# TensorE's attention steps as one straight line, in a fused cross-attention and expert kernel

## What was changed

TensorE's attention steps are written by a new function that has no loop: all 140 steps stand one behind the other. Every batch number in them is a plain number, so every wait (`after`) is on a constant and not on a sum with a turn's register. The work, its order and its semaphores are the same. VectorE, ScalarE, GpSimd and SyncE still call `for_all_steps`, and TensorE's two later stages too.

```diff
+def for_all_in_line(batches, depth, step, unroll=2):
+
+    for i in range(batches + depth):
+        step(Batch(0, i, batches, unroll))
...
-            for_all_steps(pe, BATCHES, LEAD + 4, step, 8)
+            for_all_in_line(BATCHES, LEAD + 4, step, 8)
```

## What the kernel has to compute

```python
def xattn(q, k, v, ...):              # q = layernorm(x), k = v = ctx
    wq = (q @ wq_w.T + wq_b).reshape(b, t, H, DH)      # wk, wv alike
    scores = einsum('bthd,bshd->bhts', wq, wk) / sqrt(DH)
    attn = einsum('bhts,bshd->bthd', softmax(scores), wv).reshape(b, t, d)
    return attn @ wo_w.T + wo_b

def ffn(x, ...):                      # on layernorm(x)
    expert_values, expert_indices = top_k(sigmoid(x @ gate_w + gate_b), k=2)
    expert_values = expert_values / sum(expert_values)
    all_outputs = (silu(x @ experts_wg) * (x @ experts_wu)) @ experts_wd
    return x + mlp(x, shared) + sum(expert_values * selected outputs)

x = x + xattn(layernorm(x), ctx, ctx)
x = x + ffn(layernorm(x))
```

## Baseline

| | before |
|---|---|
| median of 3 runs | 2020.99 us |
| profiled execution: its time, its span | 2025.77 us, 2023.9 us |
| TensorE busy (matmuls) | 1811.9 us, 90% of the span |
| VectorE busy | 1565.9 us, 77% |
| ScalarE busy | 1041.4 us, 51% |
| GpSimd busy | 925.0 us, 46% |
| chain that ended last | PE 60%, issue 18%, POOL 10%, DVE 7% |

### Profiler output for the unedited kernel

The page is one execution under the profiler, slowest core; times in us unless marked ns, Lnnn a source line. Parts: engine busy times, 40 slices in busy tenths (PEclk is TensorE's granted clock), DMA queues, the critical chain, the costliest instruction groups (busy, mean ns, idle before and its releaser), DMA issues.

```text
span 2023.9 us, 67238 instructions
## 1 busy us (share of the span) xinstructions
PE 1811.9 (90%) x17573; PEld 1284.6 (63%) x17574; DVE 1565.9 (77%) x6269; ACT 1041.4 (51%) x2593; POOL 925.0 (46%) x1507
## 2 busy tenths in 40 slices
PE   6999999999999999999999689999999997777776
PEld 3666666666666666666666467777777774444444
DVE  4898898898889889888998765666666666777777
ACT  2555565565556556555665423333333336666665
POOL 2354455454545455445555575000000007888887
PEclk8999999999999999999999989999999999999999
DMA  6765665665566566656665634444444445666666
GB/s 189 194 188 169 176 179 165 177 182 169 165 172 178 164 177 184 170 164 177 179 189 149 205 120 142 145 143 143 145 145 145 143 148 167 194 196 198 196 197 180
DMA packets 255129, 344.51 MB, mean 170 GB/s; under 512 B 36387, under 2 KB 222116, under 8 KB 246692
## 3 DMA queue, kind: packets, MB, share of 16 engines
q1 hardware_dynamic: 191140, 238.53, 41.4%
q0 software_dynamic: 24576, 67.14, 11.7%
q10 hardware_dynamic: 39168, 35.67, 5.1%
HBM read 194.40 MB, written 146.80 MB: 169 GB/s over the span
## 4 chain that ended last, share of the span: by engine, by line
PE 60%; issue 18%; POOL 10%; DVE 7%; DMA 2%; ACT 1%; POOLq 1%; DVEq 0%; ACTq 0%; SPq 0%
PE b L1043 30%; PE ps_s L1043 19%; POOL q_room L568 6%; DVE neg_max L767 4%; PE ps_s L1212 3%; PE b L1121 2%; POOL gather_row L554 1%; PE b L1224 1%; POOL expert_in L492 1%; PE b L1085 1%; ACT qk_hi L633 1%; PE ps_s L1116 1%; PE b L1107 1%; PE b L1112 1%; DMA expert_in<-xn,slot_int 1%
## 5 line engine op out<-in xcount | busy, mean ns | idle before, releaser
L767 DVE TENSOR_REDUCE neg_max<-ps_s 128x8 f32<-128x1024 f32 x256 | 300.3, 1214 | 39.6 <-PE ps_s L1043 39.6
L479 POOL TENSOR_TENSOR mv<-ve,minus_half 128x1 f32<-128x1 f32 x256 | 142.9, 558 | 406.1 <-DVE ve L737 406.1
L492 POOL DMA_INDIRECT expert_in<-xn,slot_int x256 | 259.1, 1012 | 77.4 <-issue 77.0
L1043 PE MATMUL ps_s<-eg_sb,v_room 128*128 x1088 | 284.5, 384 | 1.3 <-DVE v_room L989 0.8
L590 ACT ACTIVATE probs<-ps_s 128x1024 f32<-128x1024 f32 x256 | 248.1, 1021 | 70.3 <-PE ps_s L1043 70.3
L568 POOL DMA_INDIRECT q_room<-expert_out,gather_row x256 | 253.4, 990 | 59.6 <-issue 41.2
L554 POOL COPY gather_row<-out_row 128x2 uint32 (+1 forms) x128 | 29.6, 231 | 432.4 <-DMA expert_out<-k_room 431.8
L982 DVE COPY v_room<-b 128x128 f32<-128x128 f32 x272 | 79.3, 292 | 172.9 <-PE b L1224 172.7
L578 ACT ACTIVATE v_room<-ps_s 128x256 f32<-128x256 f32 x272 | 104.6, 385 | 203.2 <-PE ps_s L1212 201.4
L1043 PEld LDWEIGHTS ps_s<-eg_sb,v_room 128*128 128x128 f32 x1088 | 185.8, 191 | 23.7 <-issue 9.5
L1043 PE MATMUL b<-ed_sb,v_room 128*128 x544 | 165.7, 387 | 0.1
(11 more groups left out here) (167 smaller groups left out, 4126.2 us busy)
## 6 DMA issues: line engine op xcount, KB each, us to landing
v_room<-expert_in SPq DMA_DIRECT2D x272, 128.0 KB, 2.1
expert_out<-k_room ACTq DMA_DIRECT2D x272, 128.0 KB, 1.7
k_room<-halves SPq DMA_DIRECT2D x128, 256.0 KB, 4.1
q_room<-halves SPq DMA_DIRECT2D x128, 256.0 KB
halves<-qk_hi SPq DMA_DIRECT2D x192, 128.0 KB, 1.8
x_sb<-in_x SPq DMA_DIRECT2D x128, 128.0 KB, 2.7
c_t<-in_ctx_t SPq DMA_DIRECT2D x32, 512.0 KB, 4.5
halves<-qk_lo SPq DMA_DIRECT2D x128, 128.0 KB, 1.8
```

The lines of the kernel that those rows point to most:

```text
L479: g.tensor_tensor(target[b.slot][:, 2:3], source[b.slot][:], minus_half[:], ALU.pow).then_inc(done, 1)
L492: g.indirect_dma_start(xs_dram[:, :], bass.IndirectOffsetOnAxis(ap=slot_int[b.slot4][:, k:k + 1], axis=0), xn2[b.slot4][:], None).then_inc ...
L767: v.tensor_reduce(neg_max[s.slot][:, pair:pair + 2, :], ps_s[:, pair:pair + 2, :].rearrange("p r (c t) -> p r c t", c=HC), axis=AX.X, op=A ...
L1043: return t.matmul(dst, left, right, start=first, stop=last, skip_group_check=shared)
```

## On the chip

The edit cost 0.66% of the run time.

The kernel became slower, by 0.66%. After the change the median is 2035.05 us (2029.78 to 2038.42, 7 runs), and beside it, on the same chip, the kernel before has 2020.99 us (2018.64 to 2025.25, 7 runs). The ratio is 1.0066, with a 95% interval of 1.005 to 1.0081.

A forecast was written before the change was run, and what follows sets the result against it. In attention TensorE was taken as the bound, with VectorE close behind. A saving of 13 x (2.84 - 1.5 + 0.8) = 28 us, rounded down to 25 us, gave 1996 us, range 1966 to 2018 us.

The forecast's parts named there:

- TensorE's gaps of 2.84 us ahead of its scores: In attention, TensorE's pauses with nothing to wait for, read as its loop's edge: ten in 700 us, 28.4 us together.
- an edge of its own: VectorE's pause between turns of its kept loop, forecast to come out as a wait at the transposition of the maxima.
- 2.42 us of idle time: VectorE's time between a turn's last work and its next reduction; its hidden edge could be anything up to 2.4 us.
- no slack: In an ordinary attention step TensorE was said to wait already 0.35 us for the maxima.
- waits on constants: In TensorE's attention steps, constant waits by themselves should bring nothing, since the rest of the turn runs without gaps.
- the size of VectorE's edge: VectorE's pause between attention turns, taken as about 1.5 us, to be subtracted from TensorE's 2.84 us.
- 13 turns: The attention loop was counted as 13 turns, each with an edge costing up to 4.46 us, about 58 us at most.
- Half of the clock's share: Of 1.62 us per edge, lost by matmuls behind TensorE's gap to a lower clock, 0.8 us was to come back.
- an edge of 2.4 us with a clock that still falls: Case for VectorE's attention edge: 13 x (2.84 - 2.4) = 6 us of gain are left.
- The fear that did not come: Straight code reaching TensorE with two 2.33 us pauses per turn: 30 us slower, 2051 us; chance of over 0.3% slower 0.09.

## Afterwards

### Why the prediction was wrong

**What was right.** Forecast was 1996 us, faster; 2035.05 us was measured, slower by 0.66%. It was right that TensorE's gaps of 2.84 us ahead of its scores belonged to its loop: with all its steps in one straight line, none is left. It was right that VectorE, which kept its loop, had an edge of its own, a pause between two turns, hidden in 2.42 us of idle time, and that this edge would come out as TensorE's wait for the maxima. That TensorE had no slack there was read from 0.35 us ahead of a weight load; before the change the matmuls behind those loads waited only 12 times between 200 and 900 us, 5.2 us in all. The conclusion held even so. That waits on constants bring nothing by themselves was not separated by a run, but the same 14 matmuls take 3.27 us in an ordinary step before and after.

**The first step that failed: the size of VectorE's edge.** It was taken as 1.5 us; it measured 25.0 / 10 = 2.5 us, within 0.35 us of TensorE's gap of 2.84. So little of the stop was removed. TensorE's waits from 160 to 1100 us (us in total, times, longest), before, with the gaps ahead of the scores first and the waits for the maxima second:

```profile
PE ps_s L1043 <- issue: 34.5, 12, 3.3
PE ps_s L1116 <- DVE max_parts L781: 7.5, 19, 0.5
```

and after, with the waits for the maxima alone:

```profile
PE ps_s L1122 <- DVE max_parts L787: 37.3, 28, 3.1
```

That is 42.0 us before and 37.3 us after: 4.7 us were gained, where the forecast had 13 x (2.84 - 1.5) = 17 us. The idle time of 2.42 us had been read as an upper bound; it was all but the value. The turns were counted as 13, but 13 turns have 12 edges between them.

**The second step that failed, with the sign: the clock.** Half of the clock's share, 0.8 us an edge, was to come back, as if less of a stop meant less of the lower clock. Instead the lower level lasted 3.4 us each time before and 6.8 us each time after, and over the same stretch it took 13.6 us of full speed in 8 falls before and 30.8 us in 9 falls after. That is 17.2 us lost against 4.7 us gained, 12.5 us in all, and the stage after attention starts 12.7 us later. The forecast named an edge of 2.4 us with a clock that still falls, but at that it expected 6 us of gain: that the clock could cost more than before was in none of its terms.

**The main cause.** The stop was kept, as VectorE's edge took the place of TensorE's, and it moved to a place in the step behind which TensorE ran twice as long at the lower clock. Three runs show it, on a chip on which the kernel before took 2026.47 us. With the straight line kept and the stop filled by 22 spare transposes, the clock stayed at 1.00 and the kernel took 2012.62 us, a ratio of 0.9923 to the kernel before in place of 1.0066. With the straight line kept and the stop put back ahead of the scores, the lower clock lasted 3.4 us again at 9 of the 10 edges where it fell, and the kernel took 2032.71 us, ratio 1.0026. With VectorE written in line as well, the stop and the lower clock both went, and the kernel took 1970.84 us, ratio 0.972.

**The fear that did not come.** The strongest way to be slower had been code that comes late to a straight line. No idle time of that kind is in TensorE's waits after, and from 300 to 500 us TensorE was busy over 99% with two engines in line. The time did end on the slower side, but by another way.

**The two levels of the clock.** Stretches of these traces stand at 0.50 or 1.00 of full speed, or are mixed of the two, and where spare transposes filled the stop they stayed at 1.00. The Trainium skill, "TensorE: Matmul & The Clock Gate", What's actually happening, has TensorE's clock at 1.2 or 2.4 GHz by how busy it has lately been. The traces agree with that.

### What to carry to other kernels

When several engines turn loops of the same length, their edges lie on top of each other, and taking one away uncovers the next: look at the idle time of the second engine at the same instant, and count its whole length as its edge until a trace shows less. Write all the engines that are near the bound in line together: here TensorE alone gave +0.66% and VectorE alone -0.75% of the time, and both together -2.8%. When a stop of TensorE moves, the price of the clock behind the old place does not move with it: here a fall cost 1.7 us of full speed behind a stop ahead of the scores and 3.4 us behind one in the middle of the step.

### What the runs showed that was not expected

The stop of 2.6 us in the middle of a step was followed by twice as long a time at the lower clock as stops of 2.9 to 3.4 us ahead of the scores. The place is not all of it: with the stop put back ahead of the scores one fall of ten lasted 6.8 us, and with VectorE alone in line two of eight did. Nor did the length of a stop decide whether the clock fell: before the change it fell behind a stop of 2.33 us and not behind one of 3.14 us. What makes the place count was not separated further, and stays open.

The straight line moved less code, not more. The instruction queues, packets, MB and share, before:

```profile
q8 instruction: 141, 2.31, 0.5%
q14 instruction: 104, 0.85, 0.2%
```

and with both engines in line:

```profile
q8 instruction: 118, 1.93, 0.4%
q14 instruction: 72, 0.59, 0.1%
```

The first fell with TensorE's loop alone, the second with VectorE's alone, which suggests that each turn had its code brought again and that this is the edge; it was not measured by itself.
